# Expert results returned by accumulating DMA transfers, with the half taken into the second weights

**Profiler page.** How to read it: one execution, slowest core, us unless ns; L and a number is a source line. 1 busy time by engine, 2 the same in 40 slices (tenths; PEclk the granted TensorE clock), 3 DMA queues, 4 the chain that set the end, 5 groups by cost and what they waited for, 6 DMA issues and landing times. The chain is left out here.

```text
span 2225.8 us, 31261 instructions
## 1 busy us (share of the span) xinstructions
PE 1747.9 (79%) x8542; PEld 1106.5 (50%) x8542; DVE 1324.0 (59%) x2599; ACT 981.8 (44%) x2146; POOL 961.7 (43%) x712
## 2 busy tenths in 40 slices
PE   4999958888877768877999857883549999847882
PEld 3566623333333235555666526873425665527872
DVE  5555369999999956775555474223764455583222
ACT  2333255665555437763333234652343343435551
POOL 0333338888888732203333217774001110027773
PEclk9999959999999989996999977997769999968996
DMA  3422224433443410005423221113100000111115
GB/s 103 104 58 69 71 83 138 138 134 134 145 140 134 141 53 1 0 0 152 88 65 70 58 65 37 53 53 88 36 1 1 1 0 0 47 38 46 52 52 172
DMA packets 106922, 156.92 MB, mean 71 GB/s; under 512 B 20076, under 2 KB 65224, under 8 KB 106808
## 3 DMA queue, kind: packets, MB, share of 16 engines
q1 hardware_dynamic: 87672, 127.90, 19.9%
q0 software_dynamic: 10544, 23.37, 3.8%
q10 hardware_dynamic: 8592, 4.26, 0.6%
HBM read 132.54 MB, written 22.94 MB: 70 GB/s over the span
## 5 line engine op out<-in xcount | busy, mean ns | idle before, releaser
L829 POOL TENSOR_TENSOR scan_dec<-scan_dec,scan_c_all 128x1024 f32<-128x1024 f32 x128 | 300.9, 2358 | 92.6 <-DVE scan_dec L687 92.6
L687 DVE TENSOR_TENSOR_SCAN scan_dec<-scan_dec,ps 128x1024 f32<-128x1024 f32 x128 | 292.8, 2287 | 13.2
L890 PE MATMUL ps<-scan_dec,ident 128*128 128x512 f32 x512 | 253.9, 624 | 1.1 <-ACT Y L785 1.1
L680 DVE TENSOR_TENSOR ps<-scan_dtu,ps 128x1024 f32<-128x1024 f32 x128 | 157.4, 1230 | 25.0 <-PE ps L877 12.4
L781 ACT ACTIVATE scan_dec<-scan_dt,scan_a_neg 128x1024 f32<-128x1024 f32 x128 | 144.8, 1143 | 52.7 <-PE ps L890 42.1
L877 PE MATMUL ps<-scan_bc,scan_sel 128*128 128x512 bf16 x256 | 83.5, 410 | 102.0 <-DVE ps L680 99.3
L274 POOL TENSOR_TENSOR ffn_a_hid<-ffn_a_prod,ffn_a_coef 128x512 f32<-128x512 f32 x64 | 82.7, 1308 | 186.6 <-DMA ffn_a_coef<-expert_rows 102.5
L2002 POOL TENSOR_TENSOR attn_tp<-attn_powers,attn_feats 128x1280 f32 x14 | 32.6, 2331 | 287.1 <-PE ps L2138 287.1
L890 PEld LDWEIGHTS ps<-scan_dec,ident 128*128 128x128 f32 x512 | 101.2, 199 | 95.0 <-issue 72.7
L274 POOL TENSOR_TENSOR ffn_b_hid<-ffn_b_prod,ffn_b_coef 128x512 f32<-128x512 f32 x64 | 82.9, 1311 | 150.1 <-DVE ffn_b_prod L343 90.3
L397 ACT ACTIVATE ffn_b_silu<-ps 128x512 f32<-128x512 f32 x80 | 47.8, 597 | 155.4 <-PE ps L451 155.4
(11 more groups left out here) (458 smaller groups left out, 4221.6 us busy)
## 6 DMA issues: line engine op xcount, KB each, us to landing
scan_c_all<-normalised_rows SPq DMA_DIRECT2D x128, 512.0 KB, 3.8
ffn_a_coef<-expert_rows SPq DMA_DIRECT2D x32, 512.0 KB, 7.9
ffn_b_coef<-expert_rows SPq DMA_DIRECT2D x32, 512.0 KB, 7.9
normalised_rows<-ffn_c_xn SPq DMA_DIRECT2D x16, 256.0 KB, 2.3
ffn_c_y_in<-expert_rows SPq DMA_DIRECT2D x16, 256.0 KB, 2.9
normalised_rows<-ffn_d_xn SPq DMA_DIRECT2D x16, 256.0 KB, 2.3
ffn_d_y_in<-expert_rows SPq DMA_DIRECT2D x16, 256.0 KB, 5.2
out_x<-X ACTq DMA_DIRECT2D x16, 256.0 KB, 5.6
```

What stands on the lines that cost most here:

```text
L680: dve.tensor_tensor(two(2), dtu[:, u, :], two(0), ALU.mult).then_inc(inc_done, 1)
L687: dve.tensor_tensor_scan(out=dec[:, n % RS, :], data0=dec[:, n % RS, :], data1=two(2), initial=0.0, op0=ALU.mult, op1=ALU.add).then_inc(sc ...
L829: pool.tensor_tensor(dec[:, n % RS, :], dec[:, n % RS, :], c_all[:, n % CB, :], ALU.mult).then_inc(out_done, 1)
L890: last = pe.matmul(ps[:, 4 + h, :], k.ident[:], dec[:, n % RS, h * BLOCK:(h + 1) * BLOCK], start=n == 0, stop=n == N - 1)
```

**Timings so far.**

- median of 3 runs: 2223.93 us (2221.14 to 2227.68)
- the profiled execution's own time: 2227.59 us
- its span in the profile: 2225.8 us
- busy PE / DVE / ACT / POOL: 1747.9 / 1324.0 / 981.8 / 961.7 us
- mean rate of the DMA engines: 71 GB/s
- HBM read / written: 132.54 / 22.94 MB

**Computes.**

```python
x = x + 0.5 * _L1_ffn_ref(_layernorm(x), router_w, router_b, W1, b1, W2, b2)   # ffn_c
x = x + _L1_attn_ref(_layernorm(x), ...)
x = x + 0.5 * _L1_ffn_ref(_layernorm(x), router_w, router_b, W1, b1, W2, b2)   # ffn_d

# _L1_ffn_ref: each token goes to its best of E = 8 experts, D = 128, F = 512
top1 = argmax(xf @ router_w + router_b)
h = gelu(xf @ W1[e] + b1[e], approximate=False)
y = h @ W2[e] + b2[e]                       # of the token's expert alone
```

**Patch.** Both returns become sixteen DMA transfers issued by GpSimd that add the rows of HBM onto X in SBUF (`accum_op=ALU.add`). The buffers, SyncE's loads and VectorE's adds go; ffn_c's statistics and ffn_d's stores wait for the transfers themselves. Since the transfer adds without a factor, GpSimd multiplies w2 (W2 and b2) by 0.5 once, at the start of ffn_c's routing part; ffn_d uses the same halved weights.

```diff
@@ routing part, GpSimd
                 @block.gpsimd
                 def _(pool):
+                    if out is None:
+                        pool.tensor_scalar(w2[:], w2[:], 0.5, None, ALU.mult).then_inc(halved, 1)
                     for i in range(T // OG):
...
@@ return part
-        R = 4
-        y_in = sb("y_in", [P, R, TB, D])
-        y_loaded = k.sems(ctx, name, " ".join(f"y_loaded{r}" for r in range(R)))
-        resid, stats_done, stored = k.sems(ctx, name + "c", "resid stats_done stored")
+        y_added = k.sems(ctx, name, " ".join(f"y_added{i}" for i in range(NBLK)))
+        stats_done, stored = k.sems(ctx, name + "c", "stats_done stored")
         with nc.Block() as block:
-            @block.sync
-            def _(sp):
+            @block.gpsimd
+            def _(pool):
                 for i in range(NBLK):
-                    if i >= R:
-                        sp.wait_ge(resid, i - R + 1)
-                    sp.dma_start(y_in[:, i % R, :, :], y_rows[:, i * TB:(i + 1) * TB, :]).then_inc(y_loaded[i % R], 16)
+                    pool.dma_start(k.X[:, i * TB:(i + 1) * TB, :], y_rows[:, i * TB:(i + 1) * TB, :], accum_op=ALU.add).then_inc(y_added[i], 16)

             @block.vector
             def _(dve):
                 for i in range(NBLK):
-                    x_blk = k.X[:, i * TB:(i + 1) * TB, :]
-                    dve.wait_ge(y_loaded[i % R], (i // R + 1) * 16)
-                    dve.scalar_tensor_tensor(out=x_blk, in0=y_in[:, i % R, :, :], scalar=0.5, in1=x_blk, op0=ALU.mult, op1=ALU.add).then_inc(resid, 1)
+                    dve.wait_ge(y_added[i], 16)
                     if out is None:
-                        dve.wait_ge(resid, i + 1)
                         for t in range(i * TB, (i + 1) * TB):
                             dve.bn_stats(k.stats[:, t, :], k.X[:, t, :]).then_inc(stats_done, 1)
...
                     for i in range(NBLK):
-                        act.wait_ge(resid, i + 1)
+                        act.wait_ge(y_added[i], 16)
                         act.dma_start(x_rows[:, i * TB:(i + 1) * TB, :], k.X[:, i * TB:(i + 1) * TB, :]).then_inc(stored, 16)
```

More of the change, by code:

```diff
@@ L1375, in stage_expert_ffn @@
             (router_in, w_in, var_ready, std_ready, dve_step, xn_scaled, xn_ready, turned, xtp_ready, lgt_done, lgt_ready, lg_done, lg_kept, oh_ready, ranks,
-             rows_ready, lanes_ready, laned, tiled, inverted, gate) = k.sems(
+             rows_ready, lanes_ready, laned, tiled, inverted, gate, halved) = k.sems(
                 part, name, "router_in w_in var_ready std_ready dve_step xn_scaled xn_ready turned xtp_ready lgt_done lgt_ready lg_done lg_kept oh_ready ranks "
-                "rows_ready lanes_ready laned tiled inverted gate")
+                "rows_ready lanes_ready laned tiled inverted gate halved")
             n_stored = k.sems(part, name, " ".join(f"n_stored{b}" for b in range(NB)))
```

**Effect.** Run time went up by 1.4%.

The changed kernel takes 2258.89 us (median of 4 runs, 2257.59 to 2260.98), against 2225.8 us for the kernel before in 4 runs, 33 us more. The ratio on record, which is not quite the quotient of these two medians, is 1.0144 with a 95% interval of 1.0126 to 1.0162, or 32 us (28 to 36). The profiled execution took 2258.19 us, with a span of 2256.4 us, 30.6 us more than before.

The account below looks back on a forecast made before the run. VectorE was taken to bound the first return and the DMA engines the last. First return +2, last return +13 and halving nothing sum to +15 us, hence 2240 us, range 2214 to 2282.

Parts of the forecast that it names:

- An accumulating transfer counts as two plain ones: Both returns: each accumulating transfer priced as two plain ones, since the sum is read from both operands.
- The first return becomes about 31 us, 2 us longer: After first expert stage: 26.8 us of transfers at 313 GB/s, about 4 us latency and last statistics; 31 us, +2.
- The last return grows by 13 us: End of program: DMA engines set the pace; three units in place of two, 38.7 us against 25.8, +13.
- Halving the weights takes at most 13 us, in a stretch where GpSimd has nothing else to do, and counts nothing: Weights halved on GpSimd: ten times the 512 columns multiplied in 1.31 us, at most 13 us; counted as nothing.
- the forecast of 15 us: Whole kernel: +15 us, time 2240 us; slower by over 0.3% given 0.73.
- The other side: the transfer costs no more than a load, and the kernel takes 2212 us: First return falls to about 17 us, the end stays, 2212 us; faster by over 0.3% given 0.13.

**Why the direction was right and half the loss was missed.**

The main cause is two costs that add. GpSimd's halving of the weights holds VectorE back for 12 us: added alone to the kernel before, it made it 1.0053 times as long (1.0035 to 1.0072; 11.8 us). And the accumulating transfers take the DMA engines about twice a plain transfer's time, which lengthens the last return, where the engines were already full, from 28.1 to 43.5 us: with the halving moved to ScalarE, so that only the returns differ from before, the kernel was 1.0073 times as long as the kernel before (1.0056 to 1.0091; 16.3 us). Together that is 28 of the 32 us that the change's ratio of 1.0144 stands for, and the intervals cover the rest. With the last return put back on VectorE as well the ratio was 0.9998 (0.9987 to 1.0009).

*An accumulating transfer counts as two plain ones.* About right, and how right depends on the measure. Alone, in the steady middle of the first return, such transfers moved 174 GB/s. Loads and stores of the kernel before together moved 345 GB/s in its last return, 1.98 times as much; the same transfers from the same queue as plain copies, alone, moved 289 GB/s, 1.66 times as much; in packet time (33.3 against 14.3 us) they were 2.3 times a load. As plain copies they brought the last return to 29.2 us and the first to 18.5 us. The Trainium skill (Collectives: The Full Stack, "The bandwidth ceiling") puts a reduction at half the copy's rate because it reads two sources; the rates here lie around that. That the second reading is what takes the time is not shown: the plain copies went in 1280 packets and the accumulating transfers in 8448, and no run separates the two.

*The first return becomes about 31 us, 2 us longer.* It became 29.0 us, against 29.1. Taking 10.8 us of adds off VectorE bought nothing, since the same additions on the DMA engines took a block 1.59 us, as long as VectorE's 1.50 us for the add and the statistics. The pace changed hands at the same level.

*The last return grows by 13 us.* It grew by 15.4 us. A block was counted as half as long again; in the steady middle of the stretch the two streams together moved 203 GB/s, so that a block's 256 KB in and 256 KB out took 2.6 us, against 1.52 us at the 345 GB/s of before, or 1.7 times. GpSimd's issues started 0.75 us apart ((2224.2 - 2212.9) / 15) and were hidden behind the transfers, as forecast.

*Halving the weights takes at most 13 us, in a stretch where GpSimd has nothing else to do, and counts nothing.* This step failed. The duration was right, 13.27 us; that it would be free was not: it cost 12.3 us of the chain in the trace and 11.8 us when it was added alone, the larger part of what the forecast of 15 us missed. The prediction looked at whether GpSimd was idle, and not at what VectorE did meanwhile: it ran the layer norm's chain of short operations, which TensorE and ScalarE wait for, and the second of them was held for 11.34 us. The trace of the kernel before already had the sign, at a smaller scale. In the second mixture of experts, a normalisation on VectorE (L127) that elsewhere takes 0.69 us took 1.55 us when GpSimd's multiplication had begun before it, and that multiplication took 1.65 us instead of the 1.27 of those beside it when a VectorE operation with two SBUF inputs (L125) had begun first. The timeline of the kernel before:

```profile
1108.31 0.69 DVE L125 TENSOR_TENSOR ffn_b_xn<-X,rstd 128x512 f32 x1
...
1108.47 1.65 POOL L274 TENSOR_TENSOR ffn_b_hid<-ffn_b_prod,ffn_b_coef 128x512 f32<-128x512 f32 x1 [4.63 <-DVE ffn_b_prod L343]
...
1109.12 1.55 DVE L127 TENSOR_TENSOR ffn_b_xn<-ffn_b_xn,shift 128x512 f32<-128x512 f32 x1
```

The Trainium skill (SBUF — State Buffer, "Who interferes with whom") states the rule: a VectorE instruction with two SBUF inputs contends with a GpSimd instruction that reads SBUF, and the one that starts second is blocked until the first is done. The rows above and the 11.34 us agree, but for the end of the hold, which came 1.6 us before the end of GpSimd's operation in the profile. Moving the halving to ScalarE, where it took 4.45 us, brought the operation back to 0.23 us.

*The other side: the transfer costs no more than a load, and the kernel takes 2212 us.* With the same transfers as plain copies, its two returns came out about as priced: the first return fell to 18.5 us (17 were named) and the last took 29.2 us, near the 28.1 us of before. But the addition is not free, so the case did not come.

The sum: 12.3 us for the halving, 15.4 for the last return and -0.1 for the first give 27.6 us of the profiled run's 30.6. The forecast had 0, 13 and 2. About 3 us lie in the attention between the returns, which took 360.2 us (1581.6 to 1941.8) where it took 357.2 (1569.4 to 1926.6); no instruction of it changed. Part of them goes with TensorE's granted clock: it fell there once to 0.50 (1861.56 to 1863.56 us), the lower of its two levels, after TensorE had been busy for 3.2 of 4 us, and was 0.68 in the mean of 1861.56 to 1866.56 us, where the kernel before held 1.00 in the 80 us that answer to it. By these rows that is about 1.7 us, an estimate. Why it fell then and where the rest went stays open. The accumulating returns do not bring it with them: with the halving on ScalarE and both returns accumulating the attention took 356.4 us, and with only the first accumulating 355.9.

**What to carry to other kernels.**

An addition moved from VectorE into a DMA transfer is not removed: price it as about two plain transfers of DMA engine time (1.7 to 2.3 by the measures here), so it can pay only where the engines have that much free, and not where they already set the pace. An idle GpSimd is no free place for a long elementwise operation: ask what VectorE does in that time, look in the trace for VectorE operations that grow beside GpSimd's, and give the work to ScalarE if that one waits. One-off preparation belongs in the sum with its whole duration until the chain beside it is checked.

**What the runs showed of the hardware that was not expected.**

- The hold does not last quite to the end of GpSimd's operation, as the profile has it. L95, with SBUF inputs alone, ended at 1279.84 and L96 ran by 1280.14, while GpSimd's operation ended at 1281.48; L97, with one input, ended only at 1281.53. Spans on GpSimd are rough in the profile, so this is a hint that reads come free before writes, and no more.
- Stores beside accumulating transfers take longer too: the stores of the last return were 0.495 x 28.2 = 14.0 us of packet time before and 0.429 x 43.6 = 18.7 us after, for the same 8448 packets. Beside plain copies from GpSimd's queue they were 0.490 x 29.3 = 14.4 us.
- The same multiplication of 128 x 5120 float32 elements by a constant took 13.27 us on GpSimd and 4.45 us on ScalarE.
